# ScalarE squares q and k out of PSUM ahead of the copy, in a fused attention stack on one core

## The chip, the core and the metric

One core of a Trainium2 chip runs the whole program: TensorE (PE; its weight loads are shown apart as PEld), VectorE (DVE), ScalarE (ACT), GpSimd (POOL) and SyncE (SP, which issues the transfers). The metric is the device time of the program in microseconds, as the median of several runs. A profiled execution gives the trace.

## What is computed

A stack of six layers of local attention and a gated feed-forward network over 8 sequences of 512 tokens of width 128, followed by one layer of plain causal attention. The part that the change touches is the head of the local attention:

```python
qkv = x @ Wqkv                                   # 128 -> 3 * 1024
q, k, v = jnp.split(qkv, 3, -1)                  # 16 heads of 64
q = l2norm(q) * qs
k = l2norm(k) * ksc
q = q * cos * scale + rotate_half(q) * sin * scale
k = k * cos * inv + rotate_half(k) * sin * inv
out = local_attention(q, k, v)                   # windows of 32, softmax
out = out.transpose(0, 2, 1, 3).reshape(b, n, INNER)
return out @ Wo
```

`l2norm` divides each head of each token by the root of its sum of squares, so a square of every element of q and k is needed, and the element itself for the rotation. Since the norm is one number for a head, the kernel rotates first and scales by the inverse norm afterwards.

## The kernel before

The work is cut into *bodies*, one for each layer and sequence (48), and each body into 8 *steps* n = 0 to 7. A step takes in one *unit*: 128 tokens and half of the heads, so q and k of a unit are tiles of 128 x 512. Each engine runs a hand-written list of instructions for every step, and everything is pipelined over steps by fixed lags: in step n the projections of q and k are of the unit n, v's of the unit before by 2, the normalising product of GpSimd lags by 6, transposes of q and k and the scores by 7, the softmax sum and the transposes of the probabilities by 9, attend and the output transpose by 10. Nothing is reordered by a scheduler; the engines meet at semaphores (`wait_ge`, `then_inc`).

For one unit and one kind (0 is q, 1 is k) the stages around the change are these:

- TensorE projects into a PSUM bank of its own for each kind, in three float32r matmuls (`project`, L464), and tells by `projected`. It waits for `rotated` of the unit before, since VectorE reads that bank.
- ScalarE's `square` copies the bank to SBUF (`qk`, L703, `qk_copied`), then squares the copy into `sq` (L706, `squared`).
- VectorE's `rotary` multiplies the PSUM bank, its halves swapped, by the sine table (`t2`, shown as t, L923); it waits for `qk_copied`, so that ScalarE has left the bank, and tells by `rotated`. Then `sums_of_squares` reduces `sq` by head (L932).
- GpSimd's `add` multiplies the copy by the cosine table in place (L1196), waiting for `qk_copied` and `squared`, and adds t2 (L1199). A later step's `mul` applies the inverse norm (L1209), which VectorE finds in 14 small instructions over two steps (`step`, L949 and others).

In a step, the orders that matter are:

- VectorE: rotary q, sums of q, `o_sb` (L1057: attend's result times the inverse softmax sum), products of the feed-forward network, `rsum` (L1065), residual sums, rotary k, sums of k, `rinv`, the row maximum (`smax`, L1108) and its subtraction (`dsub`, L1112).
- ScalarE: exponential of `dsub` (L729), q pair, copies of the transposed q and k (L738, L746), gate (L718), copy of the transposed probabilities (`pT`, L764), k pair, v (L775), `xh` (L684), `oT` (L800). At the end of step 1 it runs a GELU (L805) with a table load ahead of it, and another ahead of the exponential that follows.
- TensorE: projection q, transposes q, projection k, transposes k, attend (L510, waits for `dsub` of the step before), output product (L586) in even steps, feed-forward pieces (L522, L549), transposes of the probabilities (L471), projection v, transposes of `o_sb`, scores (L489).

Of the kernel before, what the change touches and what calls it, by code (L numbers as in the profile page):

```python
# [34 lines left out]
ACT, ALU, AX = mybir.ActivationFunctionType, mybir.AluOpType, mybir.AxisListType  # L35
# [20 lines left out]
RING, RAW_PIECES = 8, 7  # L56


def build(nc, X, Wq, Wk, Wv, Wqkv, q_scale, k_scale, Wo, ln_g, ln_b, W1, b1, W2, b2,
          rot_tables, window_mask, causal_mask, eye, eye_bf, out):  # L60
    ctx = ExitStack()
    with ctx:
        def sb(name, shape, dt=F32):
            return ctx.enter_context(nc.sbuf_tensor(name, shape, dt))

        def sem(name):
            return ctx.enter_context(nc.semaphore(name))
# [23 lines left out]
        sq = sb("sq", [128, 2, 512])  # L91
        t2 = sb("t2", [128, 2, 2, 512])
        qk = sb("qk", [128, RING, 2, 512])
# [37 lines left out]
        ps = ctx.enter_context(nc.psum_tensor("ps", [128, 8, 512], F32))  # L131
        P_BANK, T_BANK, S_BANK, W1B = (0, 1), (2, 3, 6), 4, ps[:, 7, :]
# [3 lines left out]
        projected, projected_v, squared, rotated, reduced = sem("projected"), sem("projected_v"), sem("squared"), sem("rotated"), sem("reduced")  # L136
        qk_copied, cos_done = sem("qk_copied"), sem("cos_done")
# [34 lines left out]
        def wait(e, s, value):  # L172

            if value > 0:
                e.wait_ge(s, value)
# [5 lines left out]
        def live(i, total):  # L181
            return 0 <= i < total

        def bodies(body):


            for g in range(BODIES):
                body(g, g % BATCH, g // BATCH)
            body(BODIES, 0, None)
            body(BODIES + 1, 1, None)  # L190
            body(BODIES + 2, 2, None)
# [19 lines left out]
        def unit(g, n, lag):  # L211
            return g * UPB + (n - lag)

        def slot(n, lag, size):
            return (n - lag) % size
# [4 lines left out]
        def tslot(n, lag):  # L220
            return (n - lag) % UPB // 2
# [58 lines left out]
        def state(b, lo, width, part=slice(0, 128)):  # L280
            return xs[part, bass.ds(b * SW + lo, width)]
# [11 lines left out]
        def view_v(c):  # L293
            return c.rearrange("p (a d) -> p a d", d=DH)
# [371 lines left out]
        def _(act):  # L666
# [30 lines left out]
            def square(g, n, kind):  # L697

                u = unit(g, n, 0)
                act.wait_ge(projected, 2 * u + kind + 1)  # L700
                y = qk[:, slot(n, 0, RING), kind, :]
                wait(act, tk if kind else tq, u - RING + 1)
                nc.scalar.activation(y, ps[:, P_BANK[kind], :], ACT.Copy).then_inc(qk_copied, 1)  # L703
                act.wait_ge(qk_copied, 2 * u + kind + 1)
                wait(act, reduced, 2 * u + kind - 1)
                nc.scalar.activation(sq[:, kind, :], y, ACT.Square).then_inc(squared, 1)  # L706

            def gate_copy(g, b, layer, n, place):

# [10 lines left out]
            def body(g, b, layer):  # L720
                for n in range(UPB):
# [10 lines left out]
                    if now:  # L732
                        square(g, n, 0)
# [31 lines left out]
                    if now:  # L765
                        square(g, n, 1)
# [408 lines left out]
        @block.gpsimd  # L1175
        def _(pool):


            for buf in (xs, kT, v_sb, gate):
                last = nc.gpsimd.memset(buf[:], 0.0)  # L1180
            last.then_inc(zeroed, 1)

            def low_part(g, b, t):

                pool.wait_ge(xh_ready, g * TILES + (t + 1))
                nc.gpsimd.tensor_tensor(xl[:, t * 128:t * 128 + 128], state(b, t * 128, 128), xh[:, t * 128:t * 128 + 128].bitcast(F32), ALU.subtract).then_inc(xl_ready, 1)

            def add(g, n, kind):

                u, s = unit(g, n, 0), slot(n, 0, 2)  # L1190
                t, y = tslot(n, 0), qk[:, slot(n, 0, RING), kind, :]
                x = view_v(y)
                pool.wait_ge(qk_copied, 2 * u + kind + 1)
                pool.wait_ge(squared, 2 * u + kind + 1)
                cos = rot[:, 2 * kind, t, :].rearrange("p (o d) -> p o d", o=1).to_broadcast([128, 8, DH])
                nc.gpsimd.tensor_tensor(x, x, cos, ALU.mult).then_inc(cos_done, 1)  # L1196
                pool.wait_ge(cos_done, 2 * u + kind + 1)
                pool.wait_ge(rotated, 2 * u + kind + 1)
                nc.gpsimd.tensor_tensor(y, y, t2[:, s, kind, :], ALU.add).then_inc(summed, 1)  # L1199

            def mul(g, n, kind):

                u, s = unit(g, n, M_LAG), slot(n, M_LAG, RING)
                pool.wait_ge(newton, (u // GROUP + 1) * ROUND)
                pool.wait_ge(summed, 2 * u + kind + 1)
                x = view_v(qk[:, s, kind, :])
                col = 16 * (u % GROUP) + 8 * kind
                r = rn[:, u // GROUP % 2, col:col + 8].rearrange("p (h o) -> p h o", o=1).to_broadcast([128, 8, DH])
                nc.gpsimd.tensor_tensor(x, x, r, ALU.mult).then_inc(normed, 1)  # L1209

            def body(g, b, layer):
                for n in range(UPB):
                    now, ffn = live(unit(g, n, 0), NUNITS), live(g - 2, BODIES)
                    if live(unit(g, n, M_LAG), NUNITS):
                        mul(g, n, 0)
                        mul(g, n, 1)
                    if b == 0 and n == 0 and layer is not None:
                        pool.wait_ge(rot_ready, layer + 1)
                    if now:
                        add(g, n, 0)  # L1220
                    if n % 2 == 0:
                        if n < UPB - 2 and now:
                            low_part(g, b, n // 2 + 1)
                        elif n == UPB - 2 and live(g + 1, BODIES):
                            low_part(g + 1, (b + 1) % BATCH, 0)
                    if now:
                        add(g, n, 1)
                    if n == LNB_AT and ffn:
                        pool.wait_ge(xnh_ready, g - 1)
                        nc.gpsimd.tensor_tensor(xn_lo[:, :], xn, xn_hi[:, :].bitcast(F32), ALU.subtract).then_inc(xnl_ready, 1)  # L1230

            low_part(0, 0, 0)
            bodies(body)
# [45 lines left out]
```

## Time and profile before

| | |
|---|---|
| median of 3 runs | 3523.86 us (3520.87 to 3531.17) |
| profiled execution | 3525.28 us |
| its span, first to last instruction | 3523.5 us |
| TensorE clock granted, share of full speed | 0.983 |
| PE, PEld busy | 3241.9 us (92%), 2539.0 us (72%) |
| DVE busy | 2816.8 us (80%) |
| ACT busy | 2640.4 us (75%) |
| POOL busy | 2878.6 us (82%) |
| chain that ended last | PE 54%, DVE 19%, issue 14%, ACT 11%, POOL 2% |

A busy time says how full an engine is, not that it sets the time. Matmuls are pipelined and their ends are modelled, so a busy PE is not one at its peak. The chain is followed back from the last instruction, each time to what released it; "issue" is time in which the engine waited for nothing that the profile shows. Instructions of ScalarE and VectorE overlap slightly in the records: the next may start before the one ahead of it has ended.

### The profile page before, as it was taken

How to read it: one execution, taken by the hardware profiler on the slowest of the kernel's cores; microseconds unless marked ns; L12 is line 12 of the kernel's file. 1: busy time of each engine (PE TensorE's matmuls, PEld its weight loads, DVE VectorE, ACT ScalarE, POOL GpSimd, SP SyncE). 2: the span in 40 equal slices, each digit the busy share in tenths (PEclk: the TensorE clock that was granted, in tenths of full speed). 3: DMA queues.
4: the chain of work that ended last, by engine and by line, in shares of the span. 5: the costliest groups of instructions: out<-in, count | busy, mean ns of one | idle time of the engine just before them, and what ended most of it. 6: DMA issues, size and time to landing. Idle time of an engine off the chain costs nothing.

```text
span 3523.5 us, 159255 instructions
## 1 busy us (share of the span) xinstructions
PE 3241.9 (92%) x64656; PEld 2539.0 (72%) x64656; DVE 2816.8 (80%) x6588; ACT 2640.4 (75%) x4953; POOL 2878.6 (82%) x2552
## 2 busy tenths in 40 slices
PE   3899999999998999999999999999999999999968
PEld 2677777777777777777777777777777777777735
DVE  7787888878788877888887788888788887887746
ACT  4687777777787778777877778787777777788635
POOL 4998888888888888898888889888888888898600
PEclk9999999999999999999999999999999999999989
DMA  3122322222232222232222222222232222222201
GB/s 88 51 63 67 82 74 60 71 65 63 79 80 52 78 66 63 73 83 58 75 65 64 70 78 70 55 72 63 66 81 75 62 69 64 64 74 63 70 18 39
DMA packets 170000, 235.44 MB, mean 67 GB/s; under 512 B 44486, under 2 KB 65476, under 8 KB 169284
## 3 DMA queue, kind: packets, MB, share of 16 engines
q1 hardware_dynamic: 169284, 225.30, 24.4%
q8 instruction: 521, 8.54, 1.0%
q14 instruction: 195, 1.60, 0.2%
HBM read 21.75 MB, written 2.10 MB: 7 GB/s over the span
## 4 chain that ended last, share of the span: by engine, by line
PE 54%; DVE 19%; issue 14%; ACT 11%; POOL 2%; ACTq 0%; DVEq 0%; DMA 0%; POOLq 0%
PE ps L464 12%; PE ps L471 11%; PE ps L586 8%; PE ps L510 7%; PE ps L549 4%; PE ps L489 4%; PE ps L522 4%; DVE t L923 3%; DVE smax L1108 3%; ACT qk L703 3%; DVE roots L949 2%; DVE dsub L1112 2%; DVE gate L1014 2%; ACT L729 2%; DVE bst L878 1%
## 5 line engine op out<-in xcount | busy, mean ns | idle before, releaser
L1196 POOL TENSOR_TENSOR qk<-qk,rot 128x512 f32<-128x512 f32 x768 | 989.5, 1288 | 135.1 <-DVE t L923 131.5
L1199 POOL TENSOR_TENSOR qk<-qk,t 128x512 f32<-128x512 f32 x768 | 985.6, 1283 | 69.3 <-DVE t L923 9.5
L923 DVE TENSOR_TENSOR t<-ps,rot 128x512 f32<-128x512 f32 x768 | 527.6, 687 | 392.7 <-ACT qk L703 382.3
L1209 POOL TENSOR_TENSOR qk<-qk,roots 128x512 f32<-128x512 f32 x768 | 791.8, 1052 | 6.6 <-DVE roots L995 6.6
L764 ACT ACTIVATE pT<-ps 128x512 f32<-128x512 f32 x384 | 229.9, 599 | 549.6 <-PE ps L471 549.6
L464 PE MATMUL ps<-wqkv_hi,xh 128*128 128x512 f32 x1152 | 567.7, 493 | 59.9 <-ACT qT L738 44.3
L932 DVE TENSOR_REDUCE roots<-sq 128x8 f32<-128x512 f32 x768 | 521.7, 679 | 0.0
L706 ACT ACTIVATE sq<-qk 128x512 f32<-128x512 f32 x768 | 485.1, 632 | 24.4
L703 ACT ACTIVATE qk<-ps 128x512 f32<-128x512 f32 x768 | 456.7, 595 | 61.6 <-PE ps L464 61.5
L471 PE MATMUL ps<-ident,qk 128*128 128x128 f32 x3072 | 462.7, 274 | 14.8 <-POOL qk L1209 11.9
L471 PEld LDWEIGHTS ps<-ident,qk 128*128 128x128 f32 x3072 | 380.1, 141 | 129.6 <-POOL qk L1209 16.6
L464 PE MATMUL ps<-wqkv_lo,xh 128*128 128x512 f32 x1152 | 460.1, 399 | 0.0
L464 PE MATMUL ps<-wqkv_hi,xl 128*128 128x512 f32 x1152 | 459.9, 399 | 0.0
L510 PE MATMUL ps<-vw,pT 64*32 64x64 f32 x24576 | 332.0, 225 | 87.8 <-DVE dsub L1112 70.5
L586 PE MATMUL ps<-oT,wo_sb 128*128 128x128 f32 x3072 | 393.8, 281 | 0.9 <-ACT gate L718 0.9
L510 PEld LDWEIGHTS ps<-vw,pT 64*32 64x32 f32 x24576 | 274.2, 106 | 161.1 <-issue 160.8
L586 PEld LDWEIGHTS ps<-oT,wo_sb 128*128 128x128 f32 x3072 | 357.4, 191 | 18.9 <-issue 1.5
L489 PE MATMUL ps<-kT,qT 64*32 64x64 f32 x24576 | 334.0, 225 | 0.2 <-issue 0.2
L489 PEld LDWEIGHTS ps<-kT,qT 64*32 64x32 f32 x24576 | 271.0, 106 | 82.6 <-issue 82.4
L464 PEld LDWEIGHTS ps<-wqkv_hi,xh 128*128 128x128 f32 x1152 | 219.9, 191 | 111.9 <-ACT qT L738 48.5
L949 DVE TENSOR_REDUCE roots<-roots 128x75 f32<-128x150 f32 (+1 forms) x980 | 290.5, 296 | 1.2 <-DVE roots L884 0.2
L1057 DVE TENSOR_TENSOR o_sb<-ps,rinv 128x512 f32<-128x512 f32 x384 | 262.4, 683 | 33.8 <-PE ps L510 32.3
(117 smaller groups left out, 6027.5 us busy)
## 6 DMA issues: line engine op xcount, KB each, us to landing
vw<-v_sb SPq DMA_DIRECT2D x1152, 128.0 KB
vw<-v_sb SPq DMA_DIRECT2D x768, 64.0 KB, 2.1
wqkv_raw<-L_ffn_Wqkv SPq DMA_DIRECT2D x36, 256.0 KB, 3.4
qk<-L_attn_X SPq DMA_DIRECT2D x16, 256.0 KB, 2.8
wo_sb<-L_ffn_Wo SPq DMA_DIRECT2D x6, 512.0 KB, 4.2
out<-t SPq DMA_DIRECT2D x8, 256.0 KB, 2.3
w_raw<-L_ffn_W SPq DMA_DIRECT2D x6, 341.0 KB, 3.1
w_sb<-L_ffn_W SPq DMA_DIRECT2D x12, 57.0 KB
```

What stands on the lines that cost most here:

```text
L464: m = nc.tensor.matmul(bank, lhs[i], rhs[i], start=i == 0, stop=i == 2)
L471: m = nc.tensor.transpose(ps[:, t_bank(kind, n), i * 128:i * 128 + 128], source[:, i * 128:i * 128 + 128], ident[:, :])
L489: m = nc.tensor.matmul(ps[WIN * w:WIN * w + WIN, S_BANK + par, hp * 64:hp * 64 + 64], qT[rows, s, hp, WIN * w:WIN * w + WIN], kt[rows, hp, ...
L510: m = nc.tensor.matmul(ps[WIN * w:WIN * w + WIN, S_BANK + par, 256 + hp * 64:320 + hp * 64], pT[rows, s, hp, WIN * w:WIN * w + WIN], vw[ro ...
L586: m = nc.tensor.matmul(W1B[:, 0:128], wo_sb[:, c, :], oT[:, s, c, :], start=c == 0, stop=c == 7)
L703: nc.scalar.activation(y, ps[:, P_BANK[kind], :], ACT.Copy).then_inc(qk_copied, 1)
L706: nc.scalar.activation(sq[:, kind, :], y, ACT.Square).then_inc(squared, 1)
L923: nc.vector.tensor_tensor(t2[:, s, kind, :].rearrange("p (h a d) -> p h a d", a=2, d=DH // 2), x, sin, ALU.mult).then_inc(rotated, 1)
L932: nc.vector.tensor_reduce(n2[:, n // GROUP, col:col + 8], view_v(sq[:, kind, :]), AX.X, ALU.add).then_inc(reduced, 1)
L1196: nc.gpsimd.tensor_tensor(x, x, cos, ALU.mult).then_inc(cos_done, 1)
L1199: nc.gpsimd.tensor_tensor(y, y, t2[:, s, kind, :], ALU.add).then_inc(summed, 1)
L1209: nc.gpsimd.tensor_tensor(x, x, r, ALU.mult).then_inc(normed, 1)
```

## The change

In `square`, ScalarE now squares the PSUM bank itself and then copies the same bank. The square no longer waits for the copy, and the copy waits for nothing but its place in `qk` (`transposed_q` or `transposed_k`, of a unit eight steps back). The semaphores keep their meaning: `squared` comes first now, `qk_copied` second. GpSimd's `add` drops its wait for `squared`.

```diff
             def square(g, n, kind):
 
                 u = unit(g, n, 0)
                 act.wait_ge(projected, 2 * u + kind + 1)
-                y = qk[:, slot(n, 0, RING), kind, :]
+                wait(act, reduced, 2 * u + kind - 1)
+                x = ps[:, P_BANK[kind], :]
+                nc.scalar.activation(sq[:, kind, :], x, ACT.Square).then_inc(squared, 1)
                 wait(act, tk if kind else tq, u - RING + 1)
-                nc.scalar.activation(y, ps[:, P_BANK[kind], :], ACT.Copy).then_inc(qk_copied, 1)
-                act.wait_ge(qk_copied, 2 * u + kind + 1)
-                wait(act, reduced, 2 * u + kind - 1)
-                nc.scalar.activation(sq[:, kind, :], y, ACT.Square).then_inc(squared, 1)
+                nc.scalar.activation(qk[:, slot(n, 0, RING), kind, :], x, ACT.Copy).then_inc(qk_copied, 1)
...
             def add(g, n, kind):
...
                 pool.wait_ge(qk_copied, 2 * u + kind + 1)
-                pool.wait_ge(squared, 2 * u + kind + 1)
```

The order of ScalarE before, over one step in the middle of the program, from its q pair on (`transposed_q` and the like are the program's names of tq, tk, to; the wait in brackets is what the row waits for):

```order
L703 ACTIVATE qk<-ps 128x512 [waits transposed_q,projected]
L706 ACTIVATE sq<-qk 128x512 [waits reduced,qk_copied]
L738 ACTIVATE qT<-ps 128x512 [waits scored,transposed_q]
L746 ACTIVATE kT<-ps 128x4x128 [waits scored,transposed_k]
L764 ACTIVATE pT<-ps 128x512 [waits attended,transposed_p]
L703 ACTIVATE qk<-ps 128x512 [waits transposed_k,projected]
L706 ACTIVATE sq<-qk 128x512 [waits reduced,qk_copied]
L775 ACTIVATE v_sb<-ps 128x512 [waits vw_edge0,vw_ready1,projected_v]
```

And the same step in the changed kernel:

```order
L703 ACTIVATE sq<-ps 128x512 [waits reduced,projected]
L705 ACTIVATE qk<-ps 128x512 [waits transposed_q]
L737 ACTIVATE qT<-ps 128x512 [waits scored,transposed_q]
L745 ACTIVATE kT<-ps 128x4x128 [waits scored,transposed_k]
L763 ACTIVATE pT<-ps 128x512 [waits attended,transposed_p]
L703 ACTIVATE sq<-ps 128x512 [waits reduced,projected]
L705 ACTIVATE qk<-ps 128x512 [waits transposed_k]
L774 ACTIVATE v_sb<-ps 128x512 [waits vw_edge0,vw_ready1,projected_v]
```

In each pair the two rows change places, the square reads `ps` in place of `qk`, the wait for `qk_copied` is gone, and the wait for `reduced` moves to the front with the square; all other rows stand where they stood. On TensorE, VectorE and SyncE the rows are the same but for line numbers, which fall by one behind L706.

GpSimd before, over one step and a half (L1196 cosine product, L1199 sum, L1209 normalising product):

```order
L1196 TENSOR_TENSOR qk<-qk,rot 128x512 [waits squared,qk_copied]
L1199 TENSOR_TENSOR qk<-qk,t 128x512 [waits rotated,cos_done]
L1196 TENSOR_TENSOR qk<-qk,rot 128x512 [waits squared,qk_copied]
L1199 TENSOR_TENSOR qk<-qk,t 128x512 [waits rotated,cos_done]
L1209 TENSOR_TENSOR qk<-qk,roots 128x512 [waits summed,newton] x2
L1196 TENSOR_TENSOR qk<-qk,rot 128x512 [waits squared,qk_copied]
```

And in the changed kernel:

```order
L1194 TENSOR_TENSOR qk<-qk,rot 128x512 [waits qk_copied]
L1197 TENSOR_TENSOR qk<-qk,t 128x512 [waits rotated,cos_done]
L1194 TENSOR_TENSOR qk<-qk,rot 128x512 [waits qk_copied]
L1197 TENSOR_TENSOR qk<-qk,t 128x512 [waits rotated,cos_done]
L1207 TENSOR_TENSOR qk<-qk,roots 128x512 [waits summed,newton] x2
L1194 TENSOR_TENSOR qk<-qk,rot 128x512 [waits qk_copied]
```

Only the wait for `squared` is gone from the cosine product; its place in GpSimd's list is the same.

## Rows read from the trace of the kernel before

**Rows 1.** The page, parts 1 and 4: busy us with share, then chain shares by line.
```profile
PE 3241.9 (92%) x64656; PEld 2539.0 (72%) x64656; DVE 2816.8 (80%) x6588; ACT 2640.4 (75%) x4953; POOL 2878.6 (82%) x2552
...
PE ps L464 12%; PE ps L471 11%; PE ps L586 8%; PE ps L510 7%; PE ps L549 4%; PE ps L489 4%; PE ps L522 4%; DVE t L923 3%; DVE smax L1108 3%; ACT qk L703 3%; DVE roots L949 2%; DVE dsub L1112 2%; DVE gate L1014 2%; ACT L729 2%; DVE bst L878 1%
```

**Rows 2.** Waits view: who waited <- for whom, us in total, times, longest.
```profile
DVE t L923 <- ACT qk L703: 382.3, 280, 5.3
...
PE ps L510 <- DVE dsub L1112: 70.5, 105, 2.1
...
PE ps L464 <- DVE t L923: 3.7, 4, 1.3
```

**Rows 3.** Groups by line and form, ScalarE: count | busy us, mean ns | idle before.
```profile
L706 ACT ACTIVATE sq<-qk 128x512 f32<-128x512 f32 x768 | 485.1, 632 | 24.4
L703 ACT ACTIVATE qk<-ps 128x512 f32<-128x512 f32 x768 | 456.7, 595 | 61.6 <-PE ps L464 61.5
```

**Rows 4.** Timeline, step 4: start us, us, engine, line, instruction, [idle before <- releaser].
```profile
1766.12 0.60 ACT L764 ACTIVATE pT<-ps 128x512 f32<-128x512 f32 x1 [3.37 <-PE ps L471]
...
1766.62 0.59 ACT L703 ACTIVATE qk<-ps 128x512 f32<-128x512 f32 x1
...
1767.24 0.63 ACT L706 ACTIVATE sq<-qk 128x512 f32<-128x512 f32 x1
...
1767.24 0.69 DVE L923 TENSOR_TENSOR t<-ps,rot 128x512 f32<-128x512 f32 x1 [0.97 <-ACT qk L703]
...
1767.78 0.58 ACT L775 ACTIVATE v_sb<-ps 128x512 f32<-128x512 f32 x1
...
1769.94 0.69 DVE L1112 TENSOR_TENSOR dsub<-ps,smax 128x512 f32<-128x512 f32 x1
...
1770.75 0.72 PEld L510 LDWEIGHTS ps<-vw,pT 64*32 64x32 f32 x64 [0.28 <-issue]
```

**Rows 5.** Timeline, step 2, and the same rotary product one body later.
```profile
1748.07 0.69 DVE L923 TENSOR_TENSOR t<-ps,rot 128x512 f32<-128x512 f32 x1 [4.16 <-ACT qk L703]
...
1750.07 0.42 PEld L471 LDWEIGHTS ps<-ident,o_sb 128*128 128x128 f32 x4 [0.30 <-DVE o_sb L1057]
...
1814.71 0.69 DVE L923 TENSOR_TENSOR t<-ps,rot 128x512 f32<-128x512 f32 x1 [4.16 <-ACT qk L703]
```

**Rows 6.** Timeline, step 3: k copy, rotary product, attend.
```profile
1757.24 0.59 ACT L703 ACTIVATE qk<-ps 128x512 f32<-128x512 f32 x1
...
1757.87 0.69 DVE L923 TENSOR_TENSOR t<-ps,rot 128x512 f32<-128x512 f32 x1
...
1762.82 0.85 PE L510 MATMUL ps<-vw,pT 64*32 64x64 f32 x64 [0.76 <-DVE dsub L1112]
```

**Rows 7.** Timeline, step 5: k copy, rotary product, attend.
```profile
1773.47 0.59 ACT L703 ACTIVATE qk<-ps 128x512 f32<-128x512 f32 x1
...
1774.46 0.69 DVE L923 TENSOR_TENSOR t<-ps,rot 128x512 f32<-128x512 f32 x1
...
1777.91 0.85 PE L510 MATMUL ps<-vw,pT 64*32 64x64 f32 x64 [0.33 <-DVE dsub L1112]
```

**Rows 8.** Timeline, step 0: rotary product, dsub, weight load of attend.
```profile
1800.30 0.69 DVE L923 TENSOR_TENSOR t<-ps,rot 128x512 f32<-128x512 f32 x1 [0.97 <-ACT qk L703]
...
1802.96 0.69 DVE L1112 TENSOR_TENSOR dsub<-ps,smax 128x512 f32<-128x512 f32 x1
...
1803.77 0.72 PEld L510 LDWEIGHTS ps<-vw,pT 64*32 64x32 f32 x64 [0.24 <-issue]
```

**Rows 9.** Timeline, steps 6 and 1: dsub and weight load of attend.
```profile
1784.52 0.69 DVE L1112 TENSOR_TENSOR dsub<-ps,smax 128x512 f32<-128x512 f32 x1
...
1786.16 0.70 PEld L510 LDWEIGHTS ps<-vw,pT 64*32 64x32 f32 x64 [0.17 <-issue]
...
1809.85 0.69 DVE L1112 TENSOR_TENSOR dsub<-ps,smax 128x512 f32<-128x512 f32 x1
...
1811.24 0.70 PEld L510 LDWEIGHTS ps<-vw,pT 64*32 64x32 f32 x64 [0.17 <-issue]
```


## The prediction

> **What bounds the kernel now.** I read the page first. TensorE is busy 92% of the span, VectorE 80%, ScalarE 75%, GpSimd 82% [rows 1]. No engine is full, so the order of the waits decides. The page's chain of waits says so too: its shares lie on many lines, and the copy of q or k (L703) and the rotary product (L923) have 3% each [rows 1]. Then the waits view, which lists who waited for whom: the rotary product of VectorE waits for ScalarE's copy, 382.3 us in 280 waits, and TensorE's attend matmuls wait for VectorE's subtraction of the score maximum (dsub, L1112), 70.5 us in 105 waits [rows 2]. The two join up: copy, rotary, sums of squares, maximum, subtraction, attend.
>
> Then the timeline of one body of eight steps, from 1748.07 to 1814.71 us, 66.6 us [rows 5]. I number the steps as the loop variable n does. Step 4 shows the pattern [rows 4]. ScalarE, idle for 3.37 us, gets the transposed probabilities (pT) at 1766.12, copies k at 1766.62 and squares it at 1767.24. VectorE's rotary product starts at 1767.24 too, at the copy's end, after 0.97 us of idleness, and dsub follows at 1769.94. The weight load of attend starts 0.81 behind the start of dsub, which is 0.69 long. That distance, 0.81, is how attend looks where VectorE is what it waits for. A longer distance is slack.
>
> **The change part by part.**
>
> *The rotary product comes later.* It waits for the copy, and the copy now stands behind a square. Call the start of the pair S. Before, the copy ended at S + 0.60 [rows 3]. Now the square starts at S. How long a square from PSUM takes stands in no row. The nearest rows are ScalarE's copy of the same 512 columns from PSUM, 595 ns, and the square from SBUF, 632 [rows 3]. I take 0.60, the same engine, source and width. The copy behind it does not depend on the square, and ScalarE starts an independent instruction before the last has ended: pT is 0.60 long and the next copy starts 0.50 after it; the square is 0.63 long and the copy of v starts 0.54 after it [rows 4]. So the new copy starts at S + 0.50 and lasts 0.58, as the copy of v does, which also follows directly. It ends at S + 1.08: the rotary product is released d = 0.48 us later. Bounds for d: 0.66 if the square stays at 0.63, with no overlap and the 0.03 between a dependent pair; 0.43 if it is 0.05 shorter than the copy and the overlap stays.
>
> The Trainium skill (Perfetto Trace Analysis, section Optimizing Scalar/DVE Operations) gives a ScalarE instruction an overhead of some 93 ns on SBUF and 51 ns on PSUM, and about twice that in profiled latency. By that, as an estimate from the page, the square would fall from 632 to some 548 ns, d to 0.43 and the result below to some 3593 us; the rows put 37 ns, not 84, between a square from SBUF and a copy from PSUM, and I stay with the rows.
>
> *ScalarE gets shorter.* Before, a pair took 0.62 from copy to square and 0.54 from square to the next instruction, 1.16 [rows 4]. Now 0.50 and 0.48, together 0.98: the square no longer waits for the copy, and its source is the quicker one. That is 0.18 us less, 768 times, but it counts only where ScalarE is the chain.
>
> *GpSimd's cosine product* is released by the copy alone, at S + 1.08. The square, which it waited for, ended at S + 1.25. So it may start 0.17 earlier. What it feeds, the sum with the rotary term, waits for the rotary product anyway, which now comes later. I cost it at nothing; if the cover were gone, it could only gain.
>
> *The PSUM bank is held longer*, since TensorE's next projection into it waits for the rotary product. That wait is 3.7 us in the whole run, 4 times [rows 2]. Nothing.
>
> *Where d lands.* Six places in a body:
> - Step 2, q: VectorE idles 4.16 us, behind the GELU on ScalarE, until the q copy ends. Then rotary, sums and o_sb; TensorE's weight load for transposing o_sb is named as waiting for it, 0.30 [rows 5]. +0.48.
> - Step 3, k: the rotary starts 0.04 after the copy's end; attend waits 0.76 for dsub [rows 6]. +0.48.
> - Step 4, k: as above, distance 0.81 [rows 4]. +0.48.
> - Step 5, k: the copy ends at 1774.06 and the rotary starts 0.40 later, as VectorE is still busy; attend waits 0.33 for dsub [rows 7]. Of d there remain 0.08, and the 0.03 from a copy's end to its rotary: +0.11.
> - Step 0, k: idle 0.97 before the rotary, distance 0.81 [rows 8]. +0.48.
> - Step 1: ScalarE is the chain here (pT, the pair, v, oT, gate, table load, GELU, table load, exponential), so the shorter pair counts: -0.18.
>
> These lie one behind another: what is late in one step moves TensorE, whose transposes of the probabilities feed pT, which stands ahead of the next k pair. So they add. In steps 1, 6 and 7 the d of the k copy finds slack: the distance is 1.39 in step 1, slack 0.58, and 1.64 in step 6, slack 0.83 [rows 9]; step 7 is like step 6. Were that slack gone, each would cost up to 0.48 more in every body. In step 2 the k copy is covered by VectorE's own delay.
>
> The sum per body is 4 x 0.48 + 0.11 - 0.18 = 1.85 us, and 48 bodies make 88.8. In the six bodies that begin a layer VectorE has table and weight work (L1033, L1005) in steps 0 to 2, so I take away two links there, 6 x 0.96 = 5.8, which leaves 83 us. The profiled execution took 3525.28 us, its span 3523.5 and 1.8 around it; that is 1.4 above the median of the runs, 3523.86. So 3525.3 + 83 = 3608.3 for such an execution and **3607 us** against the median, 2.4% slower.
>
> **The rivals.**
>
> *Only two links count.* In steps 2 and 0 TensorE is nearly as late by itself. The weight load of step 0 idled 0.24 where one with slack idles 0.17 [rows 8, 9], so it is a tie within 0.07. If I read these ties wrongly, steps 3 and 4 remain: 2 x 0.48 - 0.18 = 0.78 per body, 37 us, 3561. Against: in a tie that one side leaves by 0.48, the later side still sets the time.
>
> *The square is slow or does not overlap.* With d = 0.66 step 5 gives 0.29 and the pair saves nothing: 4 x 0.66 + 0.29 = 2.93 per body, 48 times, less 12 x 0.66 at the layers' starts: 133 us, 3657. For it: no row shows a square from PSUM. Against: pT, k and v, all from PSUM, take 0.60, 0.59 and 0.58 [rows 4].
>
> *Faster: the shorter pair is what counts.* If every rotary product had d of slack, only ScalarE's own stretch from pT in step 1 to the q pair of step 2 would change, two pairs of 0.18, 48 times: 17 us, 3507. It decides from the point where the rotary starts more than 0.48 after its copy's end. Were ScalarE the chain throughout, 768 x 0.18 = 138 us would be the limit. Against: the rotary starts at the copy's end in steps 2, 3, 4 and 0 [rows 4 to 6, 8], and ScalarE idles 3.37 us in step 4 alone. The rule of the Trainium skill named above, a smaller overhead on PSUM, speaks for this rival, since it makes every pair shorter.
>
> *The change doing something other than it says* can be left out: each engine's order is written out by hand, and the rows of the order show the swap and the dropped wait.
>
> **How the numbers follow.** The forecast (own range 3580 to 3640: the bounds of d and about one link more or less) 0.72; two links, 3561, 0.11; slow square, 3657, 0.07; faster, 3507, 0.06; no change, as the slack of some step swallows all, 0.04. A measurement of this kernel tells about 0.3%, 10.6 us, from no change. So slower has 0.72 + 0.11 + 0.07 = 0.90, same 0.04, faster 0.06. The range takes in the two links at its lower end and stops short of the slow square: 3558 to 3642.
>
> **What would show it.** Right: the rotary product's wait for the copy grows from 382.3 us by about 0.48 for each of its 280 waits, to 500 or above; the distance from dsub to the weight load of attend stays 0.81 in steps 0, 3, 4 and 5; the body takes some 68.5 us where it took 66.6; a square from PSUM takes 0.58 to 0.60 and the copy starts 0.50 after it. Wrong: a body of 66.6 us with the rotary late all the same would mean slack that I did not see; a copy that starts 0.6 or more after its square would mean that the two do not overlap; a GpSimd line with a share of the chain would mean that the cosine product mattered.

## The result and the profile after

The changed kernel takes 3595.73 us (median of 4 runs, 3586.28 to 3600.70) against 3522.77 for the kernel before (4 runs). The ratio is 1.0199, with an interval of 1.0171 to 1.0228: slower by 73 us where 83 were forecast. The profiled execution took 3599.0 us, its span 3597.2, which is 73.7 above the span of before.

The page of the changed kernel, parts 1 and 4:

```profile
PE 3243.6 (90%) x64649; PEld 2542.3 (71%) x64656; DVE 2768.1 (77%) x6588; ACT 2561.1 (71%) x4953; POOL 2874.6 (80%) x2552
...
PE 48%; DVE 21%; issue 15%; ACT 13%; POOL 2%; ACTq 0%; DMA 0%; DVEq 0%; POOLq 0%
PE ps L471 10%; PE ps L464 8%; PE ps L586 8%; PE ps L510 8%; PE ps L522 5%; PE ps L549 4%; ACT qk L705 4%; DVE dsub L1111 4%; DVE smax L1107 4%; ACT sq L703 3%; DVE t L922 3%; PE ps L489 3%; DVE roots L931 2%; DVE roots L948 2%; ACT L728 2%
```

ScalarE is busy for 79 us less than before [rows 1] and the kernel is slower all the same. The square, which was not among the lines that the page lists for the chain before, now has 3% of it (L703), and dsub (L1111) goes from 2% to 4%.

The waits view of the changed kernel, who waited for whom, with us in total, times and longest:

```profile
DVE t L922 <- ACT qk L705: 552.1, 408, 6.6
...
PE ps L510 <- DVE dsub L1111: 150.2, 197, 2.1
POOL qk L1194 <- ACT qk L705: 128.6, 61, 6.0
```

The rotary product waits 552.1 us for the copy where it was 382.3, and attend 150.2 for dsub where it was 70.5 [rows 2]. Here are the two instructions of the pair in the groups by line and form, with count, busy us, mean ns and the idle time ahead:

```profile
L705 ACT ACTIVATE qk<-ps 128x512 f32<-128x512 f32 x768 | 466.9, 608 | 0.0
L703 ACT ACTIVATE sq<-ps 128x512 f32<-128x512 f32 x768 | 460.9, 600 | 88.3 <-PE ps L464 84.7 <-DVE roots L931 2.9
```

The square from PSUM takes 600 ns, the copy right behind it 608, where they took 632 and 595 [rows 3]. The timeline of the changed kernel, step 2, then step 4, then the rotary product of step 2 one body later:

```profile
1781.79 0.58 ACT L703 ACTIVATE sq<-ps 128x512 f32<-128x512 f32 x1
1782.26 0.59 ACT L705 ACTIVATE qk<-ps 128x512 f32<-128x512 f32 x1
...
1782.88 0.69 DVE L922 TENSOR_TENSOR t<-ps,rot 128x512 f32<-128x512 f32 x1 [3.98 <-ACT qk L705]
...
1784.82 0.42 PEld L471 LDWEIGHTS ps<-ident,o_sb 128*128 128x128 f32 x4 [0.90 <-DVE o_sb L1056]
...
1801.35 0.60 ACT L763 ACTIVATE pT<-ps 128x512 f32<-128x512 f32 x1 [3.87 <-PE ps L471]
1801.84 0.59 ACT L703 ACTIVATE sq<-ps 128x512 f32<-128x512 f32 x1
1802.32 0.61 ACT L705 ACTIVATE qk<-ps 128x512 f32<-128x512 f32 x1
1802.79 0.62 ACT L774 ACTIVATE v_sb<-ps 128x512 f32<-128x512 f32 x1
1802.96 0.69 DVE L922 TENSOR_TENSOR t<-ps,rot 128x512 f32<-128x512 f32 x1 [1.46 <-ACT qk L705]
...
1805.65 0.69 DVE L1111 TENSOR_TENSOR dsub<-ps,smax 128x512 f32<-128x512 f32 x1
...
1806.46 0.72 PEld L510 LDWEIGHTS ps<-vw,pT 64*32 64x32 f32 x64 [0.77 <-issue]
...
1851.36 0.69 DVE L922 TENSOR_TENSOR t<-ps,rot 128x512 f32<-128x512 f32 x1 [3.98 <-ACT qk L705]
```

In step 4 the rotary product starts 1.12 behind the start of the pair, where it was 0.62 [rows 4], and its wait has grown from 0.97 to 1.46. The distance from dsub to the weight load of attend is still 0.81: attend still waits for VectorE, half a microsecond later. In step 2 the weight load for o_sb waits 0.90 where it waited 0.30 [rows 5]. The body is 1851.36 - 1782.88 = 68.48 us; it was 66.64.

To see where each link falls, the starts of the same events can be compared step by step. The table gives start in the changed kernel minus start before, both counted from the q pair of step 2 of the same body, in us, as the median over the 26 bodies of each trace whose length lies closest to the median of all (68.50 and 66.64 us, a difference of 1.87); these are called regular below. The lengths of a body in the experiments are medians over all 47 whole bodies; these are 66.66 before and 68.55 in the changed kernel. The last column is the distance from dsub to attend, before and after.

| step | rotary product on the path | attend | growth | distance |
|---|---|---|---|---|
| 2 | q, +0.48 | +0.42 | 0.42 | 1.03, 1.03 |
| 3 | k, +0.91 | +0.88 | 0.46 | 0.81, 0.81 |
| 4 | k, +1.38 | +1.38 | 0.50 | 0.81, 0.81 |
| 5 | k, +1.53 | +1.54 | 0.16 | 0.81, 0.81 |
| 6 | k, +2.04 | +1.55 | 0 | 1.65, 1.36 |
| 7 | k, +2.04 | +1.55 | 0 | 1.63, 1.64 |
| 0 | k, +2.04 | +2.04 | 0.50 | 0.81, 0.81 |
| 1 | k, +2.53 | +2.05 | 0 | 1.39, 0.91 |

From step 1 to the next body ScalarE is the chain and gives back about 0.18, and 2.05 becomes 1.87.

### The profile page after: what moved, and what is told of

Its sections match the earlier page's. It is cut to its first block, busy times and chain, and to the rows that moved or that the text cites. A ratio compares the mean times of both kernels' runs of the same rounds, so it can differ in the third digit from the quotient of the medians.

```text
span 3597.2 us, 157734 instructions
## 1 busy us (share of the span) xinstructions
PE 3243.6 (90%) x64649; PEld 2542.3 (71%) x64656; DVE 2768.1 (77%) x6588; ACT 2561.1 (71%) x4953; POOL 2874.6 (80%) x2552
## 4 chain that ended last, share of the span: by engine, by line
PE 48%; DVE 21%; issue 15%; ACT 13%; POOL 2%; ACTq 0%; DMA 0%; DVEq 0%; POOLq 0%
PE ps L471 10%; PE ps L464 8%; PE ps L586 8%; PE ps L510 8%; PE ps L522 5%; PE ps L549 4%; ACT qk L705 4%; DVE dsub L1111 4%; DVE smax L1107 4%; ACT sq L703 3%; DVE t L922 3%; PE ps L489 3%; DVE roots L931 2%; DVE roots L948 2%; ACT L728 2%
## 5 line engine op out<-in xcount | busy, mean ns | idle before, releaser
L922 DVE TENSOR_TENSOR t<-ps,rot 128x512 f32<-128x512 f32 x768 | 528.3, 688 | 556.2 <-ACT qk L705 552.1
L703 ACT ACTIVATE sq<-ps 128x512 f32<-128x512 f32 x768 | 460.9, 600 | 88.3 <-PE ps L464 84.7
L510 PE MATMUL ps<-vw,pT 64*32 64x64 f32 x24576 | 331.8, 224 | 159.3 <-DVE dsub L1111 150.2
L705 ACT ACTIVATE qk<-ps 128x512 f32<-128x512 f32 x768 | 466.9, 608 | 0.0
L1185 POOL TENSOR_TENSOR xl<-xs,xh 128x128 fp32r<-128x128 f32 x192 | 84.5, 440 | 316.7 <-ACT xh L684 282.1
```

Source lines behind the costliest of these rows:

```text
L510: m = nc.tensor.matmul(ps[WIN * w:WIN * w + WIN, S_BANK + par, 256 + hp * 64:320 + hp * 64], pT[rows, s, hp, WIN * w:WIN * w + WIN], vw[ro ...
L703: nc.scalar.activation(sq[:, kind, :], x, ACT.Square).then_inc(squared, 1)
L705: nc.scalar.activation(qk[:, slot(n, 0, RING), kind, :], x, ACT.Copy).then_inc(qk_copied, 1)
L922: nc.vector.tensor_tensor(t2[:, s, kind, :].rearrange("p (h a d) -> p h a d", a=2, d=DH // 2), x, sin, ALU.mult).then_inc(rotated, 1)
```

## Experiments

All of them compute the whole of the reference. Each ratio is against the kernel before on the same chip, which took 3520.84 to 3521.76 us.

Three theories were on the table. The *release* theory is the prediction's: the rotary product may read the bank only when ScalarE has left it, 0.48 us later than before. The *PSUM* theory: reading the bank twice costs time by itself. The *GpSimd* theory: the earlier cosine product disturbs something.

### Both from PSUM, the copy first

Against the kernel before:

```diff
-                act.wait_ge(qk_copied, 2 * u + kind + 1)
...
-                nc.scalar.activation(sq[:, kind, :], y, ACT.Square).then_inc(squared, 1)
+                nc.scalar.activation(sq[:, kind, :], x, ACT.Square).then_inc(squared, 1)
...
-                dve.wait_ge(qk_copied, 2 * u + kind + 1)
+                dve.wait_ge(squared, 2 * u + kind + 1)
...
-                pool.wait_ge(squared, 2 * u + kind + 1)
```

Here x is the PSUM bank, and the copy stands ahead of the square as before. The rotary product has to wait for the later of the two readers, which is now the square.

> Both still from PSUM, but the copy first and the square second, and the rotary product waits for the square, since ScalarE must have left the bank. GpSimd waits for the copy alone, which now ends about 0.5 us earlier than in the changed kernel. Release theory: the rotary product starts where it starts in the changed kernel, S + 1.1, so the same time, 3596 us within 10, ratio 1.020. GpSimd theory: its product moves by another 0.5, so well over 1.020 if it hurts, under it if an early product helps.

Measured: 3595.39 us, 1.0205 (1.0183 to 1.0226), a body of 68.5 us. The order of the two readers does not matter here: what counts is when the second one has left. Of the GpSimd theory this run says little. GpSimd's cosine product could start half a microsecond sooner than in the changed kernel, but by the medians of the trace it does so for one pair of the sixteen alone, q of step 2 (0.66 behind the start of the pair, where it was 1.14); for the others it starts where it did, within 0.03.

### The kernel before, with the rotary product released by the square

```diff
-                dve.wait_ge(qk_copied, 2 * u + kind + 1)
+                dve.wait_ge(squared, 2 * u + kind + 1)
```

This is the edit that tells the theories apart: the bank is read once, GpSimd waits as before, and only the release is late.

> The kernel before, ScalarE untouched (copy from PSUM, square from the copy), only the rotary product waits for the square in place of the copy. Release theory: d is now 0.66 (the square ends at S + 1.25, the copy at S + 0.60), with nothing gained on ScalarE: 4 x 0.66 + 0.29 = 2.93 us in a body, body 69.6 us, +105 to +135 us in all, ratio 1.030 to 1.038. PSUM theory and GpSimd theory: 0, ratio 1.000, since neither the reads of PSUM nor GpSimd's wait have changed.

Measured: 3654.46 us, 1.0376 (1.0358 to 1.0393), a body of 69.57. The waits and the timeline of this kernel, in step 4:

```profile
DVE t L923 <- ACT sq L706: 639.0, 490, 7.2
...
PE ps L510 <- DVE dsub L1112: 183.2, 200, 2.1
```

```profile
1839.35 0.59 ACT L703 ACTIVATE qk<-ps 128x512 f32<-128x512 f32 x1
1839.97 0.63 ACT L706 ACTIVATE sq<-qk 128x512 f32<-128x512 f32 x1
...
1840.63 0.69 DVE L923 TENSOR_TENSOR t<-ps,rot 128x512 f32<-128x512 f32 x1 [1.63 <-ACT sq L706]
```

The rotary product starts 1.28 behind the start of the pair, 0.66 later than before. With nothing else changed the kernel loses 133 us. That is the same mechanism at a larger dose, so the late release alone is enough, and neither a second read of PSUM nor GpSimd is needed to explain a loss.

### The new order for two pairs, and for the covered pairs

```diff
+                if (n, kind) in ((3, 1), (4, 1)):
+                    wait(act, reduced, 2 * u + kind - 1)
+                    nc.scalar.activation(sq[:, kind, :], x, ACT.Square).then_inc(squared, 1)
+                    wait(act, tk if kind else tq, u - RING + 1)
+                    nc.scalar.activation(y, x, ACT.Copy).then_inc(qk_copied, 1)
+                else:
+                    wait(act, tk if kind else tq, u - RING + 1)
+                    nc.scalar.activation(y, x, ACT.Copy).then_inc(qk_copied, 1)
+                    act.wait_ge(qk_copied, 2 * u + kind + 1)
+                    wait(act, reduced, 2 * u + kind - 1)
+                    nc.scalar.activation(sq[:, kind, :], y, ACT.Square).then_inc(squared, 1)
```

In the first kernel the k pairs of steps 3 and 4 alone get the new order. The second has the condition turned round, with every pair in the new order but the five that the prediction charges: `(n, kind) not in ((2, 0), (3, 1), (4, 1), (5, 1), (0, 1))`. GpSimd waits for both semaphores in either.

> The new order of square and copy for the k pairs of steps 3 and 4 alone; all other pairs as before, and GpSimd waits for both semaphores as before. Release theory (the time follows from how late the copy releases VectorE's rotary product, in the places where VectorE is what attend waits for): two links of 0.48 us in each of 48 bodies, +46 us, ratio 1.013, the body 67.6 us, attend's distance from dsub 0.81 in steps 3 and 4. PSUM theory (reading the bank twice on ScalarE costs by itself, wherever it is done): 2 of 16 pairs, 2/16 of the 73 us that the whole change cost, +9 us, ratio 1.003. GpSimd theory (its cosine product, released a little earlier, gets in VectorE's way): 0, since its wait for the square is back.

> The reverse: the new order for 11 of 16 pairs of a body, all but q of step 2 and k of steps 3, 4, 5 and 0; GpSimd waits for both semaphores. Release theory: the rotary products that come later are covered, the pair of k in step 1 is 0.18 us shorter on ScalarE's chain, 48 times: -9 us, ratio 0.9975, slack of attend in step 1 down from 0.58 to some 0.1. PSUM theory: 11/16 of 73 us, +50 us, ratio 1.014. GpSimd theory: 0.

Measured: 3606.04 us, 1.0237 (1.0220 to 1.0253), and 3567.22, 1.0134 (1.0113 to 1.0156). Both missed: the covered pairs are far from free, and two pairs cost more than the whole change. The second figure is about what the PSUM theory would give, but the timeline shows another cause. These are the groups of one small instruction of VectorE, which adds epsilon to the variances of the layer norm (128 x 4 numbers, once in a body, in step 3): first before, with a second small one that comes later, then in the two-pair kernel, then in the covered-pairs kernel.

```profile
L884 DVE TENSOR_TENSOR roots<-roots,mv 128x4 f32<-128x4 f32 x48 | 8.7, 182 | 1.6
...
L1041 DVE SCALAR_TENSOR_TENSOR lnm<-mv,roots 128x4 f32<-128x4 f32 x48 | 56.1, 1169 | 0.0
```

```profile
L890 DVE TENSOR_TENSOR roots<-roots,mv 128x4 f32<-128x4 f32 x48 | 43.7, 911 | 1.6
```

```profile
L890 DVE TENSOR_TENSOR roots<-roots,mv 128x4 f32<-128x4 f32 x48 | 55.3, 1152 | 1.6
```

The add takes 182 ns before and up to 1152 here, on the same four numbers of each partition. The timeline of GpSimd and VectorE around it says why, first before, then with the covered pairs:

```profile
1759.83 1.29 POOL L1196 TENSOR_TENSOR qk<-qk,rot 128x512 f32<-128x512 f32 x1
...
1761.11 0.17 DVE L884 TENSOR_TENSOR roots<-roots,mv 128x4 f32<-128x4 f32 x1
1761.19 1.27 POOL L1199 TENSOR_TENSOR qk<-qk,t 128x512 f32<-128x512 f32 x1
```

```profile
1789.20 1.28 POOL L1205 TENSOR_TENSOR qk<-qk,t 128x512 f32<-128x512 f32 x1
1789.29 1.21 DVE L890 TENSOR_TENSOR roots<-roots,mv 128x4 f32<-128x4 f32 x1
1790.42 0.19 DVE L1107 RECIPROCAL rinv<-rsum 128x8 f32<-128x8 f32 x1
```

Before, the add begins as one GpSimd product ends, 0.08 ahead of the next. With the covered pairs it begins 0.09 behind the start of a product and ends at 1790.50, 0.02 behind that product's end at 1790.48. Of the adds that begin inside a GpSimd product, 46 in this kernel end 19 to 26 ns behind its end, whatever the product has left to run, and 46 in the two-pair kernel 18 to 45 ns behind it. VectorE stands still for up to a microsecond, ahead of the row maximum and dsub. The price fits: 48 x (0.911 - 0.182) = 35 us on top of 46 for two links make 81, and 84 were measured.

### Another form of the add

The first try at taking the stall away adds the constant from a scalar, so that the instruction has one source, in both kernels:

```diff
-                nc.vector.tensor_tensor(var, var, mv[:, :, 1], ALU.add).then_inc(s_ag, 1)
+                nc.vector.tensor_scalar(var, mv[:, :, 1], 1e-5, None, ALU.add).then_inc(s_ag, 1)
```

> The first experiment again (new order for k of steps 3 and 4 alone), with one small VectorE instruction changed: the variance plus epsilon of the layer norm, in step 3, adds a constant to one source where it added two tensors from SBUF. In the first experiment that instruction took 0.97 us in place of 0.17, ending 0.02 behind a GpSimd product each time, 45 times, on the path to dsub. Release theory with that stall as the other part: the stall goes and the two links stay, +46 us, ratio 1.013. If the excess was something else, it stays at 1.024. PSUM theory: 1.003.

> The second experiment again (new order for the 11 covered pairs) with the same small change. There the instruction took 1.21 us in place of 0.17, in step 3. Release theory with the stall: -9 us, ratio 0.9975. PSUM theory: 1.014 as before, whatever that instruction does.

Measured: 3609.06 us, 1.0238 (1.0218 to 1.0259), and 3572.41, 1.0140 (1.0120 to 1.0160). Both missed, as this form stalls as long as the other:

```profile
L890 DVE TENSOR_SCALAR roots<-mv 128x4 f32<-128x4 f32 x48 | 43.5, 907 | 1.6
```

A third form widens `mv` by a column that holds epsilon and adds it by a reduction over the two columns:

```diff
-        mv = sb("mv", [128, TILES, 2])
+        mv = sb("mv", [128, TILES, 3])
...
-                nc.vector.memset(var, 1e-5).then_inc(s_ag, 1)
+                nc.vector.memset(mv[:, :, 2], 1e-5).then_inc(s_ag, 1)
...
-                    nc.vector.bn_aggr(mv[:, t, :], bst[:, t, :]).then_inc(s_ag, 1)
+                    nc.vector.bn_aggr(mv[:, t, 0:2], bst[:, t, :]).then_inc(s_ag, 1)
...
-                nc.vector.tensor_tensor(var, var, mv[:, :, 1], ALU.add).then_inc(s_ag, 1)
+                nc.vector.tensor_reduce(var, mv[:, :, 1:3], AX.X, ALU.add).then_inc(s_ag, 1)
```

> The new order for k of steps 3 and 4 alone, and the epsilon added by a TENSOR_REDUCE over the variance and a constant beside it. With a constant added to one source the instruction had still ended 0.03 behind a GpSimd product every time; the TENSOR_REDUCE instructions of the traces (L949, L932) never did. Stall theory with release theory: the instruction takes some 0.2 us whatever GpSimd does, and two links of 0.48 remain: +46 us, ratio 1.013. If the excess of the first and fifth experiment has another cause: 1.024 again.

> The new order for the 11 covered pairs, with the TENSOR_REDUCE. Stall theory with release theory: -9 us, ratio 0.9975, 0.996 to 1.000. PSUM theory: 1.014 again.

Measured: 3559.89 us, 1.0105 (1.0088 to 1.0123), with a body of 67.61, and 3508.26, 0.9962 (0.9947 to 0.9976), with a body of 66.51. The reduction takes its 164 ns in both:

```profile
L890 DVE TENSOR_REDUCE roots<-mv 128x4 f32<-128x8 f32 x48 | 7.9, 164 | 1.6
```

With the stall out of the way the prediction's bookkeeping comes out: two links make a body 0.95 longer (66.66 to 67.61), and the eleven covered pairs cost nothing and give back 0.15 a body of ScalarE's time. The PSUM theory falls here: eleven of sixteen pairs read the bank twice, and the kernel is faster. No run has the reduction in the kernel before; the add takes 182 ns there, so some 48 x 0.018 = 1 us would be its share, an estimate. The GpSimd theory holds in another form than it was put: no wait, but what its products meet on VectorE. The two-pair kernel falls by 46 us and the other by 59 for a change around one instruction on four numbers. The stall itself accounts for 48 x (0.911 - 0.164) = 36 and 48 x (1.152 - 0.164) = 47 of them. The other 10 and 12 were not taken apart; the granted clock of the profiled execution rose with the change from 0.981 to 0.985 and from 0.979 to 0.984.

### The k pair moved into ScalarE's idle time

If the release of the rotary product is what counts, an earlier one must pay. ScalarE idles 3.37 us ahead of pT in step 4 [rows 4], with the k pair queued behind pT. So the k pair is put right behind the copy of the transposed k:

```diff
                         nc.scalar.activation(kT[:, h, :, WIN + t % 2 * 128:WIN + t % 2 * 128 + 128], src, ACT.Copy).then_inc(ck, 1)
+                    if now:
+                        square(g, n, 1)
...
                         nc.scalar.activation(pT[:, s, :, :].rearrange("p a b -> p (a b)"), ps[:, t_bank("p", n), :], ACT.Copy).then_inc(cp, 1)
-                    if now:
-                        square(g, n, 1)
```

The first two kernels have the one-source add, the first with the old order in the pair, the second with the new one. The other two are the same with the reduction.

> The order of the kernel before in each pair (copy, then square of the copy), but the k pair moved ahead of the gate copy and of pT in ScalarE's list, where ScalarE idles; with the one-source layer norm instruction. Release theory: the rotary product of k no longer waits for pT; by the waits of the kernel before TensorE gains 0.13 at attend of step 4, 0.48 over steps 5 and 6, 0.07 in step 1, and ScalarE's stretch of step 1 loses a pair of 1.16 of which 0.97 count: 1.65 in a body, -79 us, ratio 0.978. PSUM theory says nothing here but for the source: 1.000 to 0.978.

> The same with the order of the changed kernel (square and copy both from PSUM), k pair early. Release theory: d of 0.48 is covered for k everywhere, and only q of step 2 still pays: 0.3 to 0.5 in a body above the run with the old order, +14 to +23 us above it, ratio to the kernel before 0.982 to 0.985. PSUM theory: the 73 us stay, so 1.02 times the run with the old order.

> Old order in each pair, k pair ahead of pT, with the TENSOR_REDUCE: the one-source instruction took 0.34 us there, so some 0.1 us in a body better than without, -5 us, ratio to the kernel before 0.971 where it was 0.973.

> Both from PSUM, k pair ahead of pT, with the TENSOR_REDUCE: the stall of 0.95 in step 3 goes, which was 0.6 in a body more than in the run with the old order. What is left between this and the run with the old order is q of step 2, 0.42 in a body: +15 to +22 us, ratio to the kernel before 0.976 to 0.978. If the excess was the PSUM source itself it stays at 0.985.

| kernel | us | ratio | interval | body, us |
|---|---|---|---|---|
| old order, one-source add | 3424.15 | 0.9726 | 0.9710 to 0.9741 | 65.04 |
| new order, one-source add | 3470.75 | 0.9855 | 0.9836 to 0.9873 | 66.06 |
| old order, reduction | 3414.80 | 0.9697 | 0.9681 to 0.9714 | 64.85 |
| new order, reduction | 3438.89 | 0.9767 | 0.9751 to 0.9784 | 65.28 |

The earlier release pays, and by more than was expected. The first kernel's body is 1.62 shorter where 1.65 were forecast, 48 x 1.62 = 78 us, but the kernel gains 97 where 79 were forecast. The rest lies outside the median body; the granted clock goes from 0.983 to 0.987, and no experiment took it apart. The third gains 9 us over the first where 5 were forecast. The third is the fastest: 3.0% under the kernel before, 5% under the changed one. Its waits, and its timeline in step 4:

```profile
ACT pT L766 <- PE ps L471: 282.7, 192, 7.0
...
DVE t L923 <- ACT qk L703: 185.8, 93, 5.1
```

```profile
1710.47 0.60 ACT L703 ACTIVATE qk<-ps 128x512 f32<-128x512 f32 x1
...
1713.84 0.69 DVE L923 TENSOR_TENSOR t<-ps,rot 128x512 f32<-128x512 f32 x1
...
1716.53 0.69 DVE L1112 TENSOR_TENSOR dsub<-ps,smax 128x512 f32<-128x512 f32 x1
...
1718.17 0.70 PEld L510 LDWEIGHTS ps<-vw,pT 64*32 64x32 f32 x64 [0.17 <-issue]
```

The copy of k starts 3.37 ahead of its rotary product, which starts with no idle time, and the distance from dsub to attend is 1.64: slack where it was 0.81. The rotary product's wait for the copy falls from 382.3 us to 185.8.

With the k copies early only step 2's q link is left for the new order to hurt. It costs 0.43 a body and 24 us with the reduction, where 15 to 22 were expected. With the one-source add it costs 46.6 us, where 14 to 23 were expected: the mean add is 895 ns against 350, and 48 x 0.545 = 26 us of stall are enough for the excess.

## Why the prediction was right, and where it was not

**The mechanism and d: right.** The copy ends 0.49 later and releases the rotary product 0.48 to 0.50 later. A late release alone slows the old kernel. With d = 0.66 the slow-square rival's price was 3657, 2.93 a body, and the kernel that has that d came to 3654.46, 2.91 a body.

**The square from PSUM: taken at 0.60, measured 0.600.** The estimate from the Trainium skill (Perfetto Trace Analysis, section Optimizing Scalar/DVE Operations) was 548 ns. The trace has 600, so it doesn't agree: the squares from the two sources differ by 32 ns here.

**The links: right.** Steps 2, 3, 4 and 0 were charged 0.48 each and show 0.42, 0.46, 0.50 and 0.50; step 5 was charged 0.11 and shows 0.16. Steps 6 and 1 had the slack that [rows 9] show, and step 7 was like step 6. Step 1 used nearly all of its own, the distance falling from 1.39 to 0.91. ScalarE's shorter pair gives its 0.18. The regular body grew by 1.87 where 1.85 were forecast.

**From a body to the whole: 90 us by the regular body, 73.7 measured.** The prediction had 88.8 and took 5.8 away, so nearly all of the 11 us between 3607 and 3595.73 come from bodies that are not regular. Of the 16 us that are missing from 48 x 1.87 some 8 lie in the five bodies with a layer's start that follow, 4 in five others, and 4 in the first body (48.01 us long before, 45.88 after); the rest about cancels.

**The term for the layers' starts: mis-sized, and for a wrong reason.** I took two links away in each of six such bodies, 5.8 us. Five of them can be compared (the first layer starts with the program). By the rotary q of step 2 they took 73.64, 74.80, 73.78, 75.00 and 73.62 us before and 74.17, 74.19, 74.46, 74.17 and 75.06 after: 1.2 longer in all, 0.24 each, not 1.85 less 0.96. The links are not missing. In the first of these bodies attend is 2.53 late in step 7, counted as in the table, where a regular body has 1.55; only then is the delay lost again, and attend of step 0 is 0.69 late, where a regular body has 2.04. Here is VectorE's table of sines and cosines there, before and after:

```profile
558.97 3.12 DVE L1033 TENSOR_TENSOR rot<-rot_base,qks 128x256 f32<-128x256 f32 x4
...
559.06 2.42 POOL L1209 TENSOR_TENSOR qk<-qk,roots 128x512 f32<-128x512 f32 x2
```

```profile
569.85 2.06 POOL L1207 TENSOR_TENSOR qk<-qk,roots 128x512 f32<-128x512 f32 x2
571.08 2.12 DVE L1032 TENSOR_TENSOR rot<-rot_base,qks 128x256 f32<-128x256 f32 x4
```

Before, the table runs beside two GpSimd products; after, VectorE arrives later, most of them are over, and the table takes 1.00 less. Over the five bodies it takes 3.12 to 3.27 before and 1.73 to 2.12 after. The rest is TensorE, which waits in this step for o_sb, behind the table. These are its first instructions after that wait, before and after:

```profile
567.18 0.33 PE L471 MATMUL ps<-ident,o_sb 128*128 128x128 f32 x1 [3.32 <-DVE o_sb L1057]
...
568.98 0.79 PE L464 MATMUL ps<-wqkv_hi,xh 128*128 128x512 f32 x1
```

```profile
578.30 0.33 PE L471 MATMUL ps<-ident,o_sb 128*128 128x128 f32 x1 [2.22 <-DVE o_sb L1056]
...
579.89 0.51 PE L464 MATMUL ps<-wqkv_hi,xh 128*128 128x512 f32 x1
```

And the windows view of the stretch that begins there, before and after (busy us and instructions of PE, PEld, DVE, ACT, POOL, then the granted clock):

```profile
568.90:571.20 2.30, 2.30 (x19) 1.82 (x8) 2.27 (x8) 0.63 (x2) 1.91 (x2) 0.50 0.01 4
```

```profile
579.90:582.20 2.30, 2.30 (x19) 1.92 (x14) 2.30 (x7) 1.50 (x4) 1.80 (x2) 1.00 0.01 4
```

Before, TensorE idled 3.32 us and then ran this stretch at a granted clock of 0.50, the lower level, 1.2 GHz; after, it idled 2.22 and kept the full clock. The same projection matmul took 0.72 to 0.80 in all five bodies before, and 0.51 in four of the five after. (In two of the four, at 1126.8 and 1686.6 us, TensorE had 3.4 us at 0.50 some 11 us earlier.) In the last it took 0.80 at a clock of 0.50, though TensorE had idled only 2.21 there too; that is the body that grew by 1.44. So the length of this wait alone doesn't decide the clock.

Five other bodies of some 71 to 72 us, the third one on from each of these, grew by only 1.08 in the mean. The granted clock tells them apart too. Two of them have 3.4 us at 0.50 in either trace, and grew by 1.74 and 1.99. The other three have 6.8 us at 0.50 before and 3.4 after, and grew by 0.52 to 0.59. Here is the first of the three, before, then after, in the same view:

```profile
1309.00:1315.60 6.60, 6.22 (x70) 3.04 (x71) 2.70 (x5) 0.13 (x1) 4.45 (x4) 0.50 0.29 72
```

```profile
1335.10:1338.30 3.20, 3.20 (x5) 1.14 (x5) 0.75 (x2) 0.00 (x0) 2.60 (x3) 0.50 0.25 63
1338.40:1341.70 3.30, 3.10 (x18) 1.94 (x16) 2.19 (x4) 2.29 (x5) 0.64 (x1) 0.99 0.68 176
```

Single bodies go the same way: three with such a stretch after alone grew by 2.89 to 3.18, and one that had it before alone by 0.08. Not all do: one body of 69.92 before has no such stretch, but TensorE stands still for 3.01 us in it with no releaser that the profile shows, and it came to 68.50. All this is read from the two traces. No experiment took it apart, and why the clock falls in one trace and not in the other stays open.

**GpSimd at nothing, "it could only gain": wrong as an argument.** The prediction's reason was that the sum with the rotary term waits anyway. In the changed kernel the outcome is nearly that: the add takes a mean of 262 ns against 182, 48 x 0.08 = 4 us. But the two-pair and covered-pairs kernels pay 35 and 47 us for what GpSimd's products meet on VectorE, and there GpSimd's waits are those of before: it is the shift of VectorE against GpSimd that costs, not the cosine product's earlier release. I looked at what the cosine product feeds, and not at what GpSimd's products meet. That it came to nearly nothing in the changed kernel is luck, since the prediction had not looked where the add falls. The table at the layers' starts looks like the same effect with the other sign.

## What to carry over

Where one engine's instruction releases another's, the order within the releasing engine can be worth more than its busy time, as here: do first what the engine on the path waits for, and better, move it into idle time ahead. Slack can be read beforehand from the distance between the start of a producer and its consumer: 0.81 meant none here, 1.39 and more meant enough for a delay of 0.48. After a retiming look at the mean of the small VectorE instructions too, since their duration can depend on which GpSimd product they meet.

## What the runs showed of the hardware

Some VectorE instructions with all their operands in SBUF that begin while a GpSimd product runs are held until that product ends. The add took at most 166 ns when it was clear of one, and 1216 (median) inside one in the covered-pairs kernel, ending some 0.02 us behind the product. L1041, which also has two sources, begins inside a product in 46 of its 48 cases before, and each time ends 18 to 24 ns behind it; its mean is 1169 ns. It lies in step 6, which has slack, so it cost little there by that argument; no run tested it. On 128 x 4 numbers the add with two sources and the one with one source were both held (911 and 907 ns), the reduction was not (164 ns). Not every element-wise form is held: before, the reciprocal of 128 x 8 (L1101) takes 187 to 204 ns and the TENSOR_SCALAR on 69 or 75 columns (L995) 225 to 235 in all their cases, though 176 and 47 of these begin with 0.3 us or more of a product still to run. The Trainium skill (SBUF — State Buffer, section Who interferes with whom) says that VectorE and GpSimd share a pair of SBUF ports as an exclusive lock, which an instruction of VectorE with two SBUF inputs, or a tensor_scalar whose operands meet the conditions of a two-port mode, can run into and a reduction never does. The traces agree: the add with two sources was held, the TENSOR_SCALAR was held on 4 columns and not on 69 or 75, and the reduction was not held. What sets the two TENSOR_SCALARs apart no run tested.

ScalarE's records grow where independent instructions follow each other closely: the copy of v has a mean of 579 ns before and 625 after, though in step 4 its start is 0.47 behind that of the instruction ahead. So a sum of such durations overstates what ScalarE needs here, and the distances between starts are the better price.
